# Cross attention: the exponentials head by head on ScalarE out of PSUM, with the maximum as bias and the sum accumulated, in place of VectorE's subtraction and sum

**Profiler page.** How to read it: one execution, slowest core, us unless ns; L and a number is a source line. 1 busy time by engine, 2 the same in 40 slices (tenths; PEclk the granted TensorE clock), 3 DMA queues, 4 the chain that set the end, 5 groups by cost and what they waited for, 6 DMA issues and landing times. The chain is left out here.

```text
span 1810.4 us, 23145 instructions
## 1 busy us (share of the span) xinstructions
PE 1450.1 (80%) x6762; PEld 673.1 (37%) x6762; DVE 1376.1 (76%) x2332; ACT 878.2 (49%) x960; POOL 430.2 (24%) x360
## 2 busy tenths in 40 slices
PE   5977665999999999999999968887768676775532
PEld 4843311332222332322322235655445454453311
DVE  3356594888788887888888446778878977879667
ACT  2233312667666665677667821257325632671260
POOL 2033202000000000000000024444545554535245
PEclk9988855999999999999999989998889888888755
DMA  7547836333333333333320140030030000000000
GB/s 236 211 154 245 230 107 82 56 53 54 56 51 54 55 54 56 55 54 54 54 57 23 55 133 1 29 99 1 4 123 24 0 28 29 24 1 0 24 0 23
DMA packets 94495, 119.82 MB, mean 66 GB/s; under 512 B 13281, under 2 KB 71585, under 8 KB 92321
## 3 DMA queue, kind: packets, MB, share of 16 engines
q1 hardware_dynamic: 91808, 109.94, 26.9%
q10 hardware_dynamic: 2560, 8.39, 1.2%
HBM read 69.46 MB, written 40.17 MB: 61 GB/s over the span
## 5 line engine op out<-in xcount | busy, mean ns | idle before, releaser
L564 DVE TENSOR_REDUCE halves<-self_for_max 128x1 f32<-128x512 f32 x960 | 599.7, 683 | 107.5 <-PE self_for_max L477 100.5
L627 ACT ACTIVATE self_probs<-self_scores 128x1024 f32<-128x1024 f32 x512 | 496.5, 1021 | 274.8 <-PE self_scores L497 274.7
L477 PE MATMUL self_for_max<-self_k,self_q 96*128 96x512 bf16 x768 | 266.0, 387 | 14.3 <-DMA self_k<-parts 10.4
L512 PE MATMUL self_acc<-self_probs,self_v 128*32 128x512 f32 x2048 | 276.2, 612 | 0.6 <-ACT self_probs L627 0.6
L497 PE MATMUL self_scores<-self_q,self_k 98*128 98x512 bf16 x768 | 228.8, 380 | 0.7 <-ACT self_probs L627 0.2
L1062 PE MATMUL tok_y_ps<-tok_vo,tok_pT 128*128 128x256 f32 x640 | 168.5, 425 | 42.0 <-DVE tok_rp L1336 40.2
L1062 PEld LDWEIGHTS tok_y_ps<-tok_vo,tok_pT 128*128 128x128 f32 x640 | 137.3, 218 | 75.9 <-DVE tok_rp L1336 36.0
L550 POOL TENSOR_TENSOR x<-x,proj_b 128x2048 f32<-128x2048 f32 x1 | 4.5, 4514 | 635.8 <-DMA x<-in_x 635.8
L477 PEld LDWEIGHTS self_for_max<-self_k,self_q 96*128 96x128 bf16 x768 | 58.9, 97 | 238.9 <-DVE halves L564 179.0
L1019 PE MATMUL tok_s_ps<-tok_qk,tok_rT 128*128 128x462 f32 (+1 forms) x384 | 140.9, 517 | 7.1 <-DVE tok_e L1360 5.0
L1048 PE MATMUL tok_t_ps<-ident,tok_e 128*128 128x128 f32 x320 | 56.0, 316 | 96.9 <-POOL tok_e L1263 63.2
(11 more groups left out here) (153 smaller groups left out, 1991.6 us busy)
## 6 DMA issues: line engine op xcount, KB each, us to landing
parts<-qkv_part SPq DMA_DIRECT2D x48, 256.0 KB, 2.6
self_q<-parts SPq DMA_DIRECT2D x144, 64.0 KB, 6.2
self_k<-parts SPq DMA_DIRECT2D x72, 128.0 KB, 6.6
qkv_swapped<-qkv_plain ACTq DMA_DIRECT2D x32, 256.0 KB, 2.5
values<-qkv_v_ext SPq DMA_DIRECT2D x32, 256.0 KB, 2.9
self_v<-values SPq DMA_DIRECT2D x16, 512.0 KB, 4.9
cross_vo<-cm_vo_out SPq DMA_DIRECT2D x4, 1280.0 KB, 4.4
tok_vo<-cross_vo SPq DMA_DIRECT2D x4, 1280.0 KB, 8.3
```

The source lines that it names most:

```text
L477: nc.tensor.matmul(for_max[:, turn(n) % 3], q[gl][0:KS, half, h, tile * P:(tile + 1) * P], k[gl][0:KS, h, keys * HALF:(keys + 1) * HALF], ...
L512: mm = nc.tensor.matmul(acc[VW * h:VW * (h + 1)], v[gl % 2][:, tile, h], probs[:, step % 2, h // 2, h % 2], start=(tile == 0), stop=(tile ...
L564: nc.vector.tensor_reduce(halves[:, half, n // 2 % 16, n % 2:n % 2 + 1], for_max[:, turn(n) % 3], AX.X, ALU.max).then_inc(max_taken, 1)
L627: nc.scalar.activation(probs[:, step % 2, pair], scores[:, pair], ACT.Exp, scale=float(D) ** -0.5).then_inc(exp_done, 1)
```

**Old kernel.**

| what | us |
|---|---|
| device time, median of 3 (1809.8 to 1818.25) | 1812.16 |
| span of the profiled execution | 1810.4 |
| TensorE busy, share of the span | 1450.1, 80% |
| VectorE busy | 1376.1, 76% |
| ScalarE busy | 878.2, 49% |
| GpSimd busy | 430.2, 24% |
| L1350, L1352: maxima, one of each, 32 times | 1.114, 0.468 |
| L1356, L1360: subtraction, one of each, 32 times | 1.121, 0.469 |
| L1167: exponential, one, 32 times | 1.231 |
| L1367: sum of each head, one, 32 times | 1.429 |
| L1263: GpSimd's product, one, 32 times | 2.448 |

**Computes.**

```python
def _L0_xattn_ref(x, context, Wq, Wk, Wv, Wo, bo):
    HEADS = 16
    DIM_HEAD = 64
    ...
    scale = d ** (-0.5)
    q = (x @ Wq).reshape(b, n, h, d).transpose(0, 2, 1, 3)
    k = (context @ Wk).reshape(b, -1, h, d).transpose(0, 2, 1, 3)
    v = (context @ Wv).reshape(b, -1, h, d).transpose(0, 2, 1, 3)
    sim = jnp.einsum('bhid,bhjd->bhij', q, k) * scale
    attn = jax.nn.softmax(sim, axis=-1)
    out = jnp.einsum('bhij,bhjd->bhid', attn, v)
    out = out.transpose(0, 2, 1, 3).reshape(b, n, h * d)
    return out @ Wo + bo
```

**Change tried.** The subtraction (L1356, L1360) and the sum (L1367) on VectorE are gone. ScalarE runs 16 activations for a tile instead of one: each reads 77 scores of one head from PSUM, takes as its bias the head's maximum times -1/8, scales by 1/8 (`DX` is 64), writes to SBUF and accumulates the sum of its output into `csum`. VectorE gets a multiplication of the 16 maxima by -1/8. The semaphore that lets TensorE write the next scores is now the end of the exponentials. The order of the work on each engine stays.

```diff
@@ -1009,7 +1009,7 @@
         def _(pe):
             def scores(b, k):
 
-                wait(pe, "s_taken", KT * b + k)
+                wait(pe, "e_done", KT * b + k)
                 if k == 0:
                     wait(pe, "rT_taken", KT * (b + 1))
                     wait(pe, "qk_in", 16 * (b + 1))
@@ -1138,7 +1138,7 @@
                         if k >= 3:
                             wait(pe, "rT_taken", KT * (b + 1) + k - 2)
                         elif cross:
-                            wait(pe, "s_taken", KT * (b + 1))
+                            wait(pe, "e_done", KT * (b + 1))
                         for c in range(CC):
                             mm = nc.tensor.transpose(s_ps[:, k % 3, c * P:(c + 1) * P], rp[:, k, c * P:(c + 1) * P], ident[:])
                         mm.then_inc(s["rT_done"], 1)
@@ -1163,9 +1163,15 @@
         @block.scalar
         def _(act):
             def exponential(b, k):
-                wait(act, "s_taken", KT * b + k + 1)
-                nc.scalar.activation(e[:, k % 2, 0:J], e[:, k % 2, 0:J], ACT.Exp,
-                                     scale=float(DX) ** -0.5).then_inc(s["e_done"], 1)
+
+                wait(act, "neg_done", KT * b + k + 1)
+                wait(act, "pt_done", 3 * (KT * b + k - 1))
+                for h in range(H):
+                    at = h % BH * S
+                    one = nc.scalar.activation(e[:, k % 2, h * S:(h + 1) * S], s_ps[:, h // BH, at:at + S], ACT.Exp,
+                                               bias=cmax[:, k % 2, h:h + 1], scale=float(DX) ** -0.5,
+                                               accum_out=csum[:, k % 2, h:h + 1])
+                one.then_inc(s["e_done"], 1)
 
             def take_turned(b, k):
                 for chunk in range(3):
@@ -1342,7 +1348,7 @@
                 nc.vector.tensor_tensor(rx[:, k], y_ps[:], rx[:, k], ALU.add).then_inc(s["y2_done"], 1)
                 statistics("x", b, k, rx[:, k], "y2_done")
 
-            def shifted(b, k):
+            def largest_scores(b, k):
 
                 two = lambda a: a.rearrange("p a (h n) -> p a h n", n=S)
                 last = s_ps[:, 2, 0:banks(2) * S].rearrange("p (h n) -> p h n", n=S)
@@ -1351,22 +1357,12 @@
                                         two(s_ps[:, 0:2, 0:BH * S]), AX.X, ALU.max)
                 nc.vector.tensor_reduce(cmax[:, k % 2, 2 * BH:H], last, AX.X, ALU.max).then_inc(s["cmax_done"], 1)
                 wait(dve, "cmax_done", KT * b + k + 1)
-
-                wait(dve, "pt_done", 3 * (KT * b + k - 1))
-                nc.vector.tensor_tensor(two(e[:, k % 2, 0:2 * BH * S].rearrange("p (a n) -> p a n", a=2)),
-                                        two(s_ps[:, 0:2, 0:BH * S]),
-                                        cmax[:, k % 2, 0:2 * BH].rearrange("p (a h) -> p a h", a=2).unsqueeze(3)
-                                        .to_broadcast([P, 2, BH, S]), ALU.subtract)
-                nc.vector.tensor_tensor(e[:, k % 2, 2 * BH * S:J].rearrange("p (h n) -> p h n", n=S), last,
-                                        cmax[:, k % 2, 2 * BH:H].unsqueeze(2).to_broadcast([P, banks(2), S]),
-                                        ALU.subtract).then_inc(s["s_taken"], 1)
-
-            def sum_exponentials(b, k):
+                nc.vector.tensor_scalar(cmax[:, k % 2], cmax[:, k % 2], -(float(DX) ** -0.5), None,
+                                        ALU.mult).then_inc(s["neg_done"], 1)
+
+            def invert_sums(b, k):
                 n = KT * b + k + 1
                 wait(dve, "e_done", n)
-                nc.vector.tensor_reduce(csum[:, k % 2], e[:, k % 2, 0:J].rearrange("p (h n) -> p h n", n=S), AX.X,
-                                        ALU.add).then_inc(s["csum_done"], 1)
-                wait(dve, "csum_done", n)
                 nc.vector.reciprocal(csum[:, k % 2], csum[:, k % 2]).then_inc(s["inv_done"], 1)
 
             def quantise_tokens(b, k):
@@ -1456,7 +1452,7 @@
             def body(b, project, cross, ffn):
                 for k in range(KT):
                     if cross:
-                        sum_exponentials(b, k)
+                        invert_sums(b, k)
                         if project and k == 0:
                             wait(dve, "heads_in", HEADS_LOAD * (b + 1))
                             nc.vector.tensor_tensor(num[:], num[:], inv[:], ALU.mult).then_inc(s["attn_out"], 1)
@@ -1473,7 +1469,7 @@
                         round_hidden(b - 1, 0)
                         round_hidden(b - 1, 1)
                     if cross and k + 1 < KT:
-                        shifted(b, k + 1)
+                        largest_scores(b, k + 1)
                     if project:
                         add_projection(b + 1, k, cross)
                         if k >= 1:
@@ -1494,7 +1490,7 @@
                     nc.vector.reciprocal(sums[:], sums[:]).then_inc(s["inverted"], 1)
                     wait(dve, "pool_consts", 2)
                 if project:
-                    shifted(b + 1, 0)
+                    largest_scores(b + 1, 0)
                 if ffn:
                     for k in range(KT):
                         wait(dve, "out_done", KT * (b - 1) + k + 1)
```

More of the change, by code:

```diff
@@ L922, in token_layers @@
         names = """sums_in inverted inverse_stored pool_consts dve_consts heads_in attn_out x_in xb_done y1_done
-            qk_in vo_in rT_done rT_taken rb_done s_done cmax_done s_taken e_done csum_done inv_done pn_done
+            qk_in vo_in rT_done rT_taken rb_done s_done cmax_done neg_done e_done inv_done pn_done
             pt_done pT_taken proj_done pv_done y2_done amax_done clip_done recip_done scale_done dq_done
```

**Estimate beforehand.** A VectorE and ScalarE loop was taken to bound the hidden-block steps, TensorE the first batch. Terms +24, +11, +8 and -12 us sum to +31, less some slack: 1838 us, range 1796 to 1885.

**Effect.** New time over old: 1.024, so slower.

| kernel | us, median | ratio to before, 95% interval |
|---|---|---|
| before | 1815.2 (1809.8 to 1818.54, 4 runs) | |
| changed | 1859.04 (1857.73 to 1860.1, 4 runs) | 1.024 (1.0214 to 1.0266) |

A forecast was written before the change was run, and what follows sets the result against it.

The forecast's parts named there:

- The bound and the direction: Whole kernel: a VectorE and ScalarE loop, 20.06 us a turn, paces hidden-block steps; slower by over 0.5% given chance 0.65.
- The price of the block: ScalarE's 16 small activations: 0.38 us each, 6.1 us a tile, with 4 to 8 us possible.
- the delivery of the sum: ScalarE's accumulated sum per activation: an extra cost shown by no row, included in the 0.38 us taken.
- A hidden step: Each step with hidden blocks: 6.1 + 0.2 - 1.23 - 3.02, about +2 us.
- the factor: VectorE's new work in the loop, replacing the sum and subtraction: about 0.2 us.
- The twelve hidden steps: The 12 steps with hidden blocks together: about +2 us each, +24 in all.
- The first batch: First batch, TensorE: scores' buffer held until exponentials end, 13.8 us a step against 12.25, 7 times, about +11.
- The other steps: The other 12 steps: ScalarE has room and VectorE's lost work helps by about 1 us each, -12.
- the starts: Serial start of each batch: 2 us more, 4 times, +8.
- slack: Whole kernel: an allowance taken off the +31 sum to reach 1838 us; 5 us.

**Why the prediction was right and where it was off.**

**The main cause.** ScalarE's block of exponentials for a tile grew from 1.23 to 5.02 us and stands in a loop of VectorE and ScalarE that sets the pace of the hidden steps, the 12 steps in which each turn also works on two of the feed-forward part's blocks of hidden channels. With the 16 activations replaced by two wide ones (1.28 us, without the maximum and without sums), and VectorE's list left as light as the change makes it, the kernel took 1785.74 us against 1859.04: the long block costs 73.3 us. That kernel is 28.6 us below the kernel before beside it (1814.34 us), which is what VectorE's lighter list is worth when ScalarE's block stays short. The change brings both, and the loss of 43.8 us (44.7 against this kernel before) is what is left when the gain is taken from the cost.

**The bound and the direction: right.** The prediction named the loop, 20.06 us a turn, closed over ScalarE's silu and `size` (the activation whose result VectorE waits for), and forecast 1838 us with slower as the likely side. The measured 1859.04 us lies in its range of 1796 to 1885, and the trace shows the loop as it was described: VectorE's wait for `size` went from 0.94 to 4.73 us. That the total fell well inside the range is in part luck, as the sum at the end shows.

**The price of the block: 6.1 us forecast, 5.02 measured.** The open term was the delivery of the sum. With the accumulation left out and the sum back on VectorE, the kernel took 1835.01 us and the 16 activations 3.57 us, so one activation with a bias costs 0.22 us back to back and the read of its accumulator 0.09; the forecast had 0.38 for both. An activation alone lasts about the 0.33 us that the prediction had worked out, but its overlap with the next one is larger than was allowed for. The Trainium skill, "ScalarE: Activation LUTs", section "What ACT_TABLE_LOAD costs", gives 280 ns + 0.833 ns an element for an activation with a bias per partition, and an overlap of 93 ns between neighbours; an estimate from it is 344 - 93 = 251 ns. This case's trace shows somewhat less, 223 ns (3.57 us over 16).

**A hidden step: +2 us forecast, +3.6 measured in a steady turn. This is the step that failed.** The prediction took the 3.02 us that VectorE is rid of, less 0.2 us for the factor (the 16 maxima times -1/8), as shortening the loop in full. They shortened the turn by 0.15 us, for two reasons, both seen when the turn is cut into pieces.

- The sum, 1.43 us, is gone, but VectorE's normalisation behind it now starts 0.17 us after GpSimd's addition of the tap (a wide addition of the feed-forward part), in place of 1.63 us, and lasts until that ends: 2.37 us to the next instruction in place of 0.91. That uses up the gain of 1.46 us. Put back on VectorE, the sum cost the turn nothing. With GpSimd's two long jobs, this addition and the product with the inverted sums, cut short in both kernels, they took 1796.14 and 1774.57 us (one run each); the normalisation took 0.38 us in the changed one, and the loss a turn fell from 3.62 to 2.02 us. Those two kernels leave out 15 heads of the product and 960 of 1024 columns of the addition.
- The subtraction, 1.12 + 0.47 us, is gone, but before ScalarE's table load of 1.28 us ran beside it, and that load cannot begin until ScalarE has copied the turned tile. Now the load ends last (1254.23 us, the maxima's factor 1253.77), and the maxima come only 3.01 us ahead of the first exponential in place of 3.16. With the subtraction put back on VectorE and the exponentials still taken head by head, the kernel took 1852.31 us and the figure was 3.16 again.

So a turn changed by 3.78 us for the longer block, less 0.15 for the subtraction, less 0.01 elsewhere: +3.62. The twelve hidden steps together grew by 36.2 us where +24 was forecast. That is 3.0 us each, not 3.6, since they are not all alike: in the first round they grew by 0.6, 5.4, 3.6 and 3.6 us. In the second of them the factor, counted at 0.2 us, took 2.25 us beside GpSimd's addition, and ScalarE waited 2.28 us for it; this cost, too, was missing in the forecast. Why the first step of a round hardly grew was not separated. The Trainium skill, "SBUF — State Buffer", section "Who interferes with whom", says of `copy`, `cast` and `tensor_scalar` on VectorE that they can take a pair of SBUF ports shared with GpSimd for the whole instruction, the other engine being blocked meanwhile, and that `tensor_reduce` on trn2 never contends. The traces agree: the sum, a `tensor_reduce`, kept its 1.43 us where GpSimd's addition started 1.08 us into it; the normalisation, a `tensor_scalar`, took 0.38 us beside the short addition and 2.34 us beside the long one.

**The first batch: +11 us forecast, -1.9 measured.** The prediction let the exponentials start 3.5 us after the scores and hold their buffer until 9.6 us after them. In the trace the scores end at 1111.90 us, the exponentials run from 1113.75 to 1118.77, 1.85 to 6.87 us after them, and TensorE comes to the next scores, right behind the values, at 1119.41: the buffer is free 0.64 us early. The step even fell from 12.25 to 11.82 us. TensorE's product with the values waits for VectorE's addition of the projection to x, which stood behind the subtraction; that wait is 0.71 us in the changed kernel and was 1.15.

```profile
1113.75 0.33 ACT L1171 ACTIVATE tok_e<-tok_s_ps,tok_cmax 128x77 f32<-128x77 f32 x1
...
1115.02 4.55 PE L1062 MATMUL tok_y_ps<-tok_vo,tok_pT 128*128 128x256 f32 x20 [0.71 <-DVE tok_rp L1342]
...
1118.47 0.30 ACT L1171 ACTIVATION_READ_ACCUMULATOR tok_e<-tok_s_ps,tok_cmax 128x1 f32 x1
...
1119.41 2.10 PE L1019 MATMUL tok_s_ps<-tok_qk,tok_rT 128*128 128x462 f32 x5
```

These are lines of the changed kernel's timeline in the first batch. Here VectorE's saved work does lie on the path and ScalarE's longer block does not, the reverse of the hidden steps.

**The other steps and the starts.** For the steps without hidden blocks -12 us was forecast. From the end of each hidden stretch to the first tile of the next batch (in the last round, to the last tile) +2.7 us was measured: -0.4, -1.8 and +5.0 in the three rounds. The first two of these hold the start of a batch each. Read apart, the steps grew by 9.9 us in all and those two starts shrank by 3.5 and 3.6. The starts were forecast at +2 each; the first two gave +1.1 and +1.6. With the wide activations the kernel was 31.7 us ahead of the kernel before at the last tile, and only 5.2 us of that came from the hidden stretches, so VectorE's work is worth something outside them, and the long block takes it back. One such step can be read: in the step after a hidden stretch ScalarE is not held by its table load but waits for VectorE. There the missing subtraction saved 1.43 us (1.74 us from the maxima to the first exponential in place of 3.17) against 3.78 for the block, and the turn grew by 2.35. Which wait decides in the others was not separated.

**The sum.** The forecast lay 25.8 us above the 1812.16 us then known for the kernel before; measured were 43.8, so it fell 18.0 short. Against the forecast's terms the hidden steps cost 12.2 us more, and the steps without hidden blocks, with two starts in them, 14.7 us more; the first batch cost 12.9 us less and the starts 5.3 us less. The 5 us of slack that the forecast took off did not show either. The end of the stage took 1.2 us more, and the rest lies ahead of the stage, where nothing was changed and the runs scatter. So errors of opposite sign cancel in part, and the total came out nearer than the terms do.

**What to carry to other kernels.**

Work taken from an engine is worth what its piece of the loop shrinks by, not its own duration: look at what the next instruction runs beside, and at what the other engine does in the shadow of the work that goes. Here 3 us less of VectorE's work a tile gave 0.15 us in the steady turns of the slowest loop, since a table load and GpSimd's addition were waiting behind it; in the step after them the subtraction alone gave 1.43 us. Cutting one wide instruction into 16 for the sake of an operand per head and a free sum costs the fixed part 16 times over: 0.31 us a head for 77 elements, of which 0.09 is the delivery of the sum, against 1.23 us for all 1232 at once.

**What the runs showed of the hardware.**

- An accumulated sum on ScalarE was not free: a second instruction for each activation, 0.09 us of pace (0.31 with it, 0.22 without, both with a bias from SBUF and scores from PSUM). Without a bias and from SBUF it was 0.25 us with the read.
- Multiplying 16 numbers a partition by a constant (L1360) took 0.18 us where GpSimd was idle and 1.00 us where it came 1.38 us into GpSimd's addition of 2.35 us; over the 32 tiles it ranged from 174 to 4314 ns. With GpSimd's long jobs cut its mean was 175 ns.
- Reading PSUM did not slow the wide exponential: 924 + 308 scores from PSUM took 1.26 us as two instructions, 1232 from SBUF 1.23 us as one.
